# Attention: value products and second outputs one step later; q's second half projected in the eighth step, two groups ahead

## The diff under test

The value products of a step are issued one step later, at the end of TensorE's next step, and the last ones after the loop. The second output normalise of a group moves from step 0 to step 1 of the next group. Q's second half (QB) is projected in step 8 instead of step 0, and for the group two ahead instead of the next; its first occurrence is added ahead of the loop. OT1 moves from step 2 to 3, BACK and LN2 from 3 to 2.

```diff
-SLOT_OF = {QB: 0, OT0: 1, OT1: 2, BACK: 3, LN2: 3, QA: 4, KA: 5, KB: 6, WO: 7, LNT: 8, LG: 8, V01: 9, V23: 10}
-FIRST_CHUNKS = 10
+SLOT_OF = {OT0: 1, BACK: 2, LN2: 2, OT1: 3, QA: 4, KA: 5, KB: 6, WO: 7, LNT: 8, LG: 8, QB: 8, V01: 9, V23: 10}
+FIRST_CHUNKS = 11
...
-    kinds += [] if last and hg == GROUPS - 1 else [QB, V01, V23]
-    kinds += [] if last and hg >= GROUPS - 2 else [KA, KB, QA]
+    kinds += [] if last and hg == GROUPS - 1 else [V01, V23]
+    kinds += [] if last and hg >= GROUPS - 2 else [KA, KB, QA, QB]
...
-                        if t == 0:
+                        if t == 1:
                             normalise(g - 1, 1)
...
-                        if t == SLOT_OF[QB] and not tail:
-                            q_products(g + 1, 1, (hg + 1) % NG, chunk_at(b, hg, QB, last), False)
+                        if t == SLOT_OF[QB] and not (last and hg >= NG - 2):
+                            q_products(g + 2, 1, (hg + 2) % NG, chunk_at(b, hg, QB, last), False)
...
+            q_products(1, 1, 1, first_chunk(10), False)
             dve.wait_ge(in_w, 96)
...
-                    pe.wait_ge(qmul, g + 4)
+                    pe.wait_ge(qmul, g + 5)
...
-                if kind in (KA, KB, QA):
+                if kind in (KA, KB, QA, QB):
...
-                elif kind in (QB, V01, V23):
-                    if g == 0 and kind != QB:
+                elif kind in (V01, V23):
+                    if g == 0:
                         pe.wait_ge(wsplit, 5)
                     project(kind, g + 1, bank)
                 elif kind in (OT0, OT1):
+                    if g == 0:
+                        pe.wait_ge(qmul, 4)
                     turn_o(kind - OT0, 2 * g + kind - OT0 + 1, bank)
...
-                        values(n, j, g)
+                        if n > 0:
+                            values(n - 1, j - 1, g if t else g - 1)
...
-                    (V23, 0, qmul, 2), (QA, 1, v2, 1), (KA, 1, v2, 2), (KB, 1, qmul, 3))):
+                    (V23, 0, qmul, 2), (QA, 1, v2, 1), (KA, 1, v2, 2), (KB, 1, qmul, 3), (QB, 1, kbd, 3))):
...
             for b in range(BATCH):
                 batch(b, b == BATCH - 1)
+            values(BATCH * BSTEPS - 1, BSTEPS - 1, NG * BATCH - 1)
```

## What the kernel has to compute

```python
def attn(x, Wq, bq, Wkv, bkv, Wo, bo):          # x: 8 x 512 x 128, 16 heads of 64
    q = x @ Wq + bq
    k, v = jnp.split(x @ Wkv + bkv, [H * DQK], axis=-1)
    q, k, v = rope(heads(q)), rope(heads(k)), heads(v)
    scores = jnp.einsum('bhqd,bhkd->bhqk', q, k) * (1.0 / np.sqrt(DQK))
    probs = softmax(jnp.where(causal, scores, -jnp.inf))
    return merge(jnp.einsum('bhqk,bhkd->bhqd', probs, v)) @ Wo + bo

def ffn(x, ...):                                # shared expert + one of 8 experts by argmax
    ...
x = x + attn(_layernorm(x), Wq, bq, Wkv, bkv, Wo, bo)
x = x + ffn(_layernorm(x), w1s, w2s, w3s, W1, W2, W3, Wg)
```

## The kernel as it stood

| what | value |
|---|---|
| median of 3 runs | 965.38 us (964.52 to 965.74) |
| the profiled execution: its time, its span | 965.75 us, 963.9 us |
| TensorE matmul (PE) busy | 857.2 us, 89% |
| VectorE (DVE) busy | 789.2 us, 82% |
| GpSimd (POOL) busy | 758.3 us, 79% |
| ScalarE (ACT) busy | 731.9 us, 76% |
| granted TensorE clock, mean | 0.976 of full speed |

### Its profile

The page is one execution under the profiler, slowest core; times in us unless marked ns, Lnnn a source line. Parts: engine busy times, 40 slices in busy tenths (PEclk is TensorE's granted clock), DMA queues, the critical chain, the costliest instruction groups (busy, mean ns, idle before and its releaser), DMA issues. The chain is left out here.

```text
span 963.9 us, 25881 instructions
## 1 busy us (share of the span) xinstructions
PE 857.2 (89%) x8697; PEld 649.5 (67%) x8697; DVE 789.2 (82%) x2143; ACT 731.9 (76%) x1926; POOL 758.3 (79%) x464
## 2 busy tenths in 40 slices
PE   3689999998998999999999999999996689999995
PEld 1456766776676667677666767676674567788884
DVE  3799888988988998898899889888996687666663
ACT  3678888888888888889988888989894456544442
POOL 3599889988988998899889889988899087255554
PEclk9799999999999999999999999999997799999998
DMA  8333333344343334443433333343374223233330
GB/s 276 66 67 68 89 79 88 87 109 93 84 97 75 75 78 107 90 93 78 99 67 68 89 67 80 79 104 82 80 225 158 66 65 105 72 39 43 44 45 8
DMA packets 75008, 84.03 MB, mean 87 GB/s; under 512 B 13312, under 2 KB 61440, under 8 KB 74624
## 3 DMA queue, kind: packets, MB, share of 16 engines
q1 hardware_dynamic: 68240, 78.16, 33.2%
q0 software_dynamic: 6640, 4.22, 3.3%
HBM read 18.39 MB, written 11.70 MB: 31 GB/s over the span
## 5 line engine op out<-in xcount | busy, mean ns | idle before, releaser
L569 ACT ACTIVATE probs<-masked,negmax 128x128 f32<-128x128 f32 (+3 forms) x512 | 286.2, 561 | 69.9 <-DVE negmax L736 68.0
L736 DVE CUSTOM_DVE_ANT_0 masked<-ps_s,causal,exp_down 128x128 f32<-128x128 f32 (+3 forms) x512 | 268.3, 543 | 16.7 <-PE ps_s L994 15.1
L744 DVE TENSOR_TENSOR pt_lo<-ps_pt,pt_hi 128x384 f16<-128x384 f32 (+1 forms) x384 | 229.4, 597 | 54.3 <-ACT pt_hi L578 51.0
L1017 PEld LDWEIGHTS ps_o<-v_parts,pt_hi 128*128 128x128 f16 x2560 | 140.3, 98 | 110.3 <-DVE pt_lo L744 62.4
L994 PE MATMUL ps_s<-stack 128*128 128x128 f16 (+3 forms) x1024 | 203.4, 301 | 4.5 <-DMA stack<-halves 4.2
L578 ACT CAST pt_hi<-ps_pt 128x384 f16<-128x384 f32 (+1 forms) x384 | 193.8, 505 | 14.9 <-PE ps_pt L1003 12.6
L1003 PE MATMUL ps_pt<-ident,probs 128*128 128x128 f32 x1280 | 203.4, 273 | 0.0
L1017 PE MATMUL ps_o<-v_parts,pt_hi 128*128 128x64 f16 x2560 | 164.3, 193 | 34.4 <-DVE pt_lo L744 31.7
L1003 PEld LDWEIGHTS ps_pt<-ident,probs 128*128 128x128 f32 x1280 | 160.5, 141 | 38.1 <-ACT probs L569 1.2
L430 POOL TENSOR_TENSOR rot<-prod 128x1024 f32<-128x1024 f32 x62 | 146.3, 2360 | 49.5 <-issue 47.1
L415 POOL TENSOR_TENSOR prod<-k_half,rope 128x1024 f32<-128x1024 f32 x64 | 149.8, 2365 | 22.7 <-ACT k_half L542 13.4
(11 more groups left out here) (188 smaller groups left out, 1901.1 us busy)
## 6 DMA issues: line engine op xcount, KB each, us to landing
stack<-halves SPq DMA_DIRECT2D x512, 96.0 KB, 2.2
we_raw<-w_experts_dram SPq DMA_DIRECT2D x8, 768.0 KB, 6.6
routed<-zero_row SPq DMA_DIRECT2D x13, 193.5 KB, 3.2
rows<-routed SPq DMA_DIRECT2D x39, 64.5 KB, 1.9
xn<-xn_t SPq DMA_DIRECT2D x9, 256.0 KB, 2.7
xt_all<-xt SPq DMA_DIRECT2D x9, 256.0 KB, 2.7
rope<-rope_dram SPq DMA_DIRECT2D x1, 2048.0 KB, 10.7
xt_raw<-xt_all SPq DMA_DIRECT2D x8, 256.0 KB, 3.0
```

Of the source, the lines that this page charges most:

```text
L569: last = nc.scalar.activation(probs[u][:, cols], masked[u][:, cols], ACT.Exp, bias=negmax[:, par, i, h:h + 1], scale=-1.0, accum_out=rowsu ...
L736: last = nc.vector.tensor_tensor_reduce(out=masked[u][:, cols], in0=ps_s[:, j % 2, cols], in1=causal[:, SEQ - P * (i + 1):], scale=exp_dow ...
L744: nc.vector.tensor_tensor(pt_lo[u][:, :, :].rearrange("p k q -> p (k q)"), ps_pt[:, j % 2, 0:len(UNITS[u]) * P], pt_hi[u][:, :, :].rearran ...
L1017: last = nc.tensor.matmul(out, pt[:, blk, :], v_parts[:, par, v, k, h * DHEAD:(h + 1) * DHEAD], start=(k == 0 and pt is pt_hi[u] and v == ...
```

## Measured

Change in run time: +0.5%.

| | before | after |
|---|---|---|
| median, measured together (4 runs each) | 964.95 us (963.21 to 965.74) | 970.21 us (969.44 to 970.74) |
| ratio after / before, 95% interval | | 1.005 (1.0033 to 1.0066) |
| span of the profiled execution | 963.9 us | 968.8 us |
| TensorE waits before value products, 100 to 700 us | 24.0 us | 0 |
| TensorE waits before projections and turned outputs for VectorE, same stretch | none that is listed | 28.4 us |

What follows compares the result with a forecast made beforehand. No engine was taken as saturated; waits between TensorE, VectorE and ScalarE hold the attention steps together. The sum was 965.4 - 11 (TensorE's waits) + 1 (ahead of the loop) = 955 us, range 941 to 967.

Steps and rivals of the forecast that it cites:

- one term of 11 us for TensorE's waits: Attention loop: 40% of the 0.86 us wait a group counted as gained, 0.35 us x 32 groups = 11 us.
- one of 1 us lost ahead of the loop: Ahead of the loop: one q product of 1.27 us now comes before the first scores, costing 1 us.
- So the 24.0 us, 0.86 us a group, should almost leave TensorE: Before the value products: one step's delay puts about 0.7 us of work ahead of waits of some 0.5 us.
- The second part removes a burst: VectorE, step 0: second normalise (0.69 us) and q's product (1.27 us) stand behind 1.3 us of regular work.
- Afterwards each stands in a lighter step: After the change the normalise, q's product and both turned outputs each stand in a lighter step; no size given.
- The strongest other way named: VectorE-ScalarE loop alone sets the step; step-8 product lengthens remainder waits 0.2 us a group: 972 us; slower by over 0.2%: 0.16.

## Looking back

### Why the prediction was wrong

The forecast was 955 us, 10 us faster, from one term of 11 us for TensorE's waits and one of 1 us lost ahead of the loop. The kernel took 970.2 us, 5.3 us slower.

**The main cause of the measured outcome is that the gain of one part was lost to the order of VectorE's instructions in step 8, and the other part cost time.** Taking q's product out of step 0 was worth 10.2 us: moved alone, with VectorE's readers of the layer norm's and the router's chunk issued ahead of it in step 8, it gave 954.4 us against 964.6 us before. In the change those readers stand behind q's product, and the projection of v waits for them: TensorE stood 11.2 us between 100 and 700 us, 1.18 us in each group 1 and 0.56 us in each group 2. Turning round nothing but this order brought the changed kernel from 970.2 to 958.7 us and the wait to 0.2 us. With the readers behind, moving q's half alone took 963.9 us, so the order takes away the whole gain. What makes the kernel slower than before on top of that is the delay of the value products with its two companions (the normalise one step later, OT1 one step later): 970.2 us with it, 963.9 us without.

**"So the 24.0 us, 0.86 us a group, should almost leave TensorE": right, and worth nothing.** The wait left TensorE. The step that failed is the next, that 40% of it, 11 us, would be gained. The delay with its companions cost time in all three settings tried: 969.2 against 965.0 us with q's half in step 0, 970.2 against 963.9 us with it in step 8, and 958.7 against 954.4 us with the readers first, so 4 to 6 us. The term had the wrong sign. The fastest kernel kept 18.3 us of waits before the value products. A warning was in the rows: TensorE waited for VectorE, VectorE waited 45.0 us for ScalarE and ScalarE 55.0 us for VectorE. With the delay and q's half in step 0 these two waits stood at 48.2 and 51.0 us, nearly as before: TensorE's wait had gone and the other two engines went no faster.

**Why the delay costs rather than leaving the time alone is only partly shown.** The loop of the groups, from the first reciprocal to the last at a granted clock of 1.00, grew by 4.4, 5.0 and 2.8 us in the three settings. In all three, 0.2 us a batch entry came up in each of the same two intervals: group 0 to 1 (22.36 to 22.58, 23.07 to 23.29, 22.37 to 22.57 us) and group 3 to the next group 0 (21.71 to 21.92, 21.30 to 21.49, 21.29 to 21.49 us). With q's half in step 0, TensorE waited 19.1 us for the second normalise, which the delay puts one step later behind q's product. With q's half in step 8 TensorE hardly waited for it, and the cost remained. Putting OT1, BACK and LN2 back gave 957.9 us against 958.7 us, within the uncertainty: one interval gained 0.11 us, another lost 0.14. The time after the loop, which the delay leaves with one more block of value products, shows no cost of its own: it was 226.5 to 229.8 us in the eight kernels and went with the clock granted there, shortest at 0.96 (a kernel with the delay) and longest at 0.92. The rest lies in the delay itself or in the normalise's place; the two were not tried apart, and the cause stays open.

**"The second part removes a burst": right, and larger than thought.** It is the 10.2 us above. In the trace before, ScalarE stood 0.85 us in step 1 for row maxima that were behind q's product on VectorE; with q's product in step 8 it did not, and its waits for row maxima fell from 55.0 to 32.8 us. The prediction gave this part no term of its own. That its 955 us lies near the 954.4 us of the kernel without the delay and with the readers first is chance: the only large term of its sum was the wrong one.

**"Afterwards each stands in a lighter step": this failed in two groups of four.** The table of slots has LNT (group 1) and LG (group 2) in step 8. Moving q's half there puts two chunks in one step of these groups, and then v's in steps 9 and 10, on two banks. The forecast looked at VectorE's load by step and not at which chunk frees which bank. The move alone, with the readers behind, still gained in two intervals (0.39 and 0.41 us) and lost in two (0.71 and 0.13 us), and took 963.9 us, no different from before.

**The strongest other way named** was near in its time, 972 us, and had half the mechanism. Right was that taking away TensorE's waits gains nothing and that the new product delays the value chunks; that the loop between VectorE and ScalarE alone sets the step fits the runs but was not tried by itself. Wrong was where: it expected longer waits before v's remainder. These were 11.9 us before and 11.7 us after; the wait came before v's projection instead, 11.2 us where there had been none.

**Ahead of the loop** 1 us was expected to be lost. The first reciprocal came at 65.0 us before and 64.8 us after, so no loss shows; over the eight kernels that moment lay between 63.5 and 66.2 us, so 1 us could hardly be told.

### What to carry to other kernels

When a chunk is moved into a step that it shares, write down for each shared bank which instruction reads it last, and put that reader ahead of longer work in its engine's queue: here that order was worth 11.5 us, more than either part of the change. A wait that a trace shows on the busiest engine may be worth nothing if the engine that ended it is itself held by a ring of waits; ask who that one waits for, and follow it until the chain closes. And look at the groups one by one: between 200 and 300 us the shares of busy time hardly moved (TensorE 93.08 and 92.85%), while the intervals of the four groups named the two places that lost.

### What the runs showed that was not expected

Waits of TensorE were poor predictors of the time in both directions. With the readers first, taking away its waits of 0.49 us and 1.06 us before chunks of steps 3 and 5 changed nothing in all (958.7 and 957.9 us), while taking away waits of 1.18 and 0.56 us before those of step 9 gained 1.6 us for a batch entry, about as much as they summed to. Whether another engine then stands does not tell the two kinds apart: behind the wait of 1.18 us VectorE stood 0.46 us for scores and ScalarE 1.53 us for the projection of v, but behind the one of 1.06 us ScalarE stood 0.41 us for k's projection, and behind the one of 0.49 us in group 1 it stood 0.49 us for the transposes.

Sums of ScalarE's waits did no better. It waited 34.1 us for row maxima in the kernel of 958.7 us, 48.3 us in that of 957.9 us, and 30.3 us in that of 963.9 us. Only the intervals between repeated instructions said which part of a group had gained or lost.
